# An expert-choice layer's scatter with the expert's output stationary, and its sum turned back by TensorE

## The chip, the cores and the metric

One kernel on one core of a Trainium2 chip computes eight layers over 32 sequences of 256 tokens with 128 features. The metric is the time of one execution on the device, in microseconds (us), as the median of several runs.

The engines, as the profile calls them: PE multiplies matrices and writes to PSUM (its weight loads are shown as PEld), DVE and ACT work on vectors and can read PSUM, POOL (GpSimd) here only copies and hands out semaphore credits, SP starts transfers. A matmul has a stationary operand, which a weight load puts into the array, and a moving one, whose columns stream past it.

## What is computed

The change touches the last stage of an expert-choice layer, which runs twice, as `ffn_f` and `ffn_h`, each time on all 32 sequences:

```python
def _L1_ffn_ref(x, gate_w, w1, w2):
    n, t, d = x.shape                       # 32, 256, 128
    k = int(EXPERT_CAP * t / NUM_EXPERTS)   # 64 tokens for each of 8 experts
    probs = softmax(x @ gate_w)
    g, m = top_k(transpose(probs, (0, 2, 1)), k)
    xin = x[m]                              # each expert's tokens
    h = gelu(einsum('nekd,edf->nekf', xin, w1))
    h = einsum('nekf,efd->nekd', h, w2)
    weighted = g[..., None] * h
    out = zeros((n * t, d), float32).at[flat_idx].add(weighted)
    return out.astype(bfloat16)             # x = x + out
```

The sum of the experts' outputs is rounded to bf16 before it is added to x.

## The kernel before

`expert_choice_ffn` first picks the tokens in two earlier stages. They leave, for each token and expert, the slot that the token has in the expert's list (`slot_all`) and its weight (`p_all`). The stage that the change touches then does gather and scatter as matmuls with 0/1 matrices. The expert weights lie in SBUF throughout, and the stage has no transfers of its own.

A loop of 16 turns (`turns`) takes two sequences (s = 0, 1) a turn. Within a turn, for each expert e of eight:

- `expand(e)` on PE: four matmuls (128 x 128, moving 128) give the hidden layer in `H[e % 2]`; ACT makes the Gelu of it (L1781) into `h`. A table load precedes the first Gelu of each turn.
- `turn(e)` on PE: two transposes of `selp`, the 0/1 selection times the weights, into `TR`; DVE copies that to `selT` (L1823).
- `contract(e)` on PE: four matmuls into `Y[e % 2]`; DVE copies the result to `yd` (L1835). Rows 0 to 63 of `yd` are the expert's 64 tokens of sequence 0, rows 64 to 127 those of sequence 1.
- `scatter(e)` on PE (L1750): the expert's outputs are added to the tokens they belong to, in PSUM, `O[s]` for sequence s.

f32 matmuls show as two passes each in the trace. The order on PE is written out by hand, with a lag: in step e come expand(e), turn(e), contract(e-1), scatter(e-2). The work for the next turn is put in between. In step 7, after turn(7), `gather(0)` (L1708) multiplies the normalised tokens of the next turn's sequence 0 with its selection (two matmuls, moving 512, into the one buffer `G`); in step 8, after scatter(5) and ahead of contract(7), `gather(1)` does it for sequence 1. It waits until ACT has copied `G` to `xin` (`take(0)`, L1772); `take(1)` follows.

At the end of a turn ACT casts `O[0]` and `O[1]` to bf16 in `ob` (L1787, L1788), behind both takes. DVE multiplies the next turn's selection with the weights (`weigh`, L1807, four operations), then adds `ob` to x and takes statistics (`residual`, L153 and L156) for both sequences. The next turn's expand(0) on PE waits for take(1) and for `weigh`; its scatter(0) waits until the casts have emptied `O`. On DVE the next turn's copies of `selT` stand behind the residual, and turn(1) waits for the first of them, since `TR` is one buffer.

All engines run their instructions in order; a semaphore wait holds up what is behind it on the engine. At the start of the stage POOL gives the credits that let the first waits pass.

Of the kernel before, what the change touches and what calls it, by code (L numbers as in the profile page):

```python
# [14 lines left out]
BF16 = mybir.dt.bfloat16  # L15
# [4 lines left out]
P = 128  # L20
D = 128
T = 256
# [126 lines left out]
def residual(sh, vec, c, i, y, done):  # L149


    x = sh.x[:, bass.ds(2 * i, 2), :]
    n = c.mark(vec.tensor_tensor(x, x, y, ALU.add))  # L153
    c.need(n)
    for k in range(2):
        ins = vec.bn_stats(sh.stats[:, bass.ds(2 * i + k, 1), :], sh.x[:, bass.ds(2 * i + k, 1), :])  # L156
    if done is not None:
        ins.then_inc(done.sem, 1)
# [1427 lines left out]
def expert_choice_ffn(sh, w, name):  # L1586
# [7 lines left out]
    nc, NE, NS = sh.nc, 8, sh.seqs  # L1594
# [6 lines left out]
    with ExitStack() as ctx:  # L1601
# [69 lines left out]
        with Stage(nc, name) as st:  # L1671
# [2 lines left out]
            xin = st.sb("xin", [P, 2, NE, KEEP])  # L1674
            selT, h = st.sb("selT", [P, 3, T]), st.sb("h", [P, 2, HC * P])
            yd = st.sb("yd", [P, 3, D])
            ob = st.sb("ob", [P, 4, D], BF16)
            G, TR = st.ps("gather_ps", 512), st.ps("selT_ps", 512)
            H = [st.ps("h0_ps", 512), st.ps("h1_ps", 512)]
            Y = [st.ps("y0_ps", 512), st.ps("y1_ps", 512)]  # L1680
# [6 lines left out]
            down, down_sb = st.semaphore("down", NE, True), st.semaphore("down_sb", NE, True)  # L1687
            turned, turned_sb = st.semaphore("turned", NE, True), st.semaphore("turned_sb", NE, True)
            scattered = st.semaphore("scattered", NE, True)
            rounded, out_read = st.semaphore("rounded", 1, True), st.semaphore("out_read", 1, True)  # L1690

            def prev(eng, sig, i, m):
                if m > 0:
# [4 lines left out]
            with nc.Block() as block:  # L1698

                @block.gpsimd  # L1700
                def _(pool):
                    st.give_credits(pool)

                @block.tensor
                def _(pe):
                    def gather(s):
                        for k in range(2):
                            ins = pe.matmul(G[:], xhat[:, 2 * s + k, :], sel[:, 2 * s + k].rearrange("p e c -> p (e c)"),  # L1708
                                            start=(k == 0), stop=(k == 1))
                        ins.then_inc(gathered.sem, 1)  # L1710

                    pe.wait_ge(sel_ready.sem, 1)
                    gather(0)
                    pe.wait_ge(gathered_sb.sem, 1)
                    gather(1)
                    with pe.Fori(0, turns) as i:
                        pe.wait_ge(gathered_sb.sem, gathered_sb.now(i))
                        pe.wait_ge(selp_ready.sem, selp_ready.now(i))

                        def expand(e):  # L1720
                            prev(pe, gelu_done, i, e - 1)
                            for m in range(HC):
                                w0 = (e * HC + m) * P
                                ins = pe.matmul(H[e % 2][:, P * m:P * m + P], w["F_w1"][:, w0:w0 + P], xin[:, :, e, :], start=True, stop=True)  # L1724
                            ins.then_inc(up.sem, 1)

                        def turn(e):
                            prev(pe, turned_sb, i, e)
                            for k in range(2):
                                ins = pe.transpose(TR[:, P * k:P * k + P], selp[:, k, e].rearrange("p s c -> p (s c)"), sh.c("ident"))  # L1730
                            ins.then_inc(turned.sem, 1)

                        def contract(e):
                            pe.wait_ge(gelu_done.sem, gelu_done.now(i, e + 1))
                            prev(pe, down_sb, i, e - 1)
                            for m in range(HC):
                                w0 = (e * HC + m) * P
                                ins = pe.matmul(Y[e % 2][:, 0:D], h[:, e % 2, P * m:P * m + P], w["F_w2"][:, w0:w0 + P], start=(m == 0), stop=(m == HC - 1))  # L1738
                            ins.then_inc(down.sem, 1)

                        def scatter(e):
                            pe.wait_ge(down_sb.sem, down_sb.now(i, e + 1))
                            pe.wait_ge(turned_sb.sem, turned_sb.now(i, e + 1))
                            if e == 0:
                                pe.wait_ge(rounded.sem, rounded.last(i))
                            for k in range(2):
                                for s in range(2):
                                    r = slice(64 * s, 64 * s + 64)

                                    ins = pe.matmul(O[s][:, P * k:P * k + P], selT[r, e % 3, P * k:P * k + P], yd[r, e % 3, :],  # L1750
                                                    start=(e == 0 and k == 0), stop=(e == NE - 1), skip_group_check=True)
                            ins.then_inc(scattered.sem, 1)

                        for e in range(NE + 2):
                            if e < NE:
                                expand(e)
                                turn(e)
                            if e == NE - 1:
                                pe.wait_ge(sel_ready.sem, i + 2)
                                gather(0)  # L1760
                            if e == NE:
                                pe.wait_ge(gathered_sb.sem, 2 * i + 3)
                                gather(1)
                            if 1 <= e <= NE:
                                contract(e - 1)
                            if e >= 2:
                                scatter(e - 2)

                @block.scalar
                def _(act):  # L1770
                    def take(s):
                        act.copy(xin[:, s].rearrange("p e c -> p (e c)"), G[:]).then_inc(gathered_sb.sem, 1)  # L1772

                    for s in range(2):
                        act.wait_ge(gathered.sem, s + 1)
                        take(s)
                    with act.Fori(0, turns) as i:
                        for e in range(NE):
                            act.wait_ge(up.sem, up.now(i, e + 1))
                            prev(act, down, i, e - 1)  # L1780
                            act.activation(h[:, e % 2, :], H[e % 2][:], ACT.Gelu_apprx_tanh).then_inc(gelu_done.sem, 1)  # L1781
                        for s in range(2):
                            act.wait_ge(gathered.sem, 2 * i + 3 + s)
                            take(s)
                        act.wait_ge(scattered.sem, scattered.now(i))
                        act.wait_ge(out_read.sem, out_read.last(i))
                        act.copy(ob[:, 0:2, :].rearrange("p k d -> p (k d)"), O[0][:, 0:T])  # L1787
                        act.copy(ob[:, 2:4, :].rearrange("p k d -> p (k d)"), O[1][:, 0:T]).then_inc(rounded.sem, 1)  # L1788

                @block.vector  # L1790
                def _(vec):
# [24 lines left out]
                    with vec.Fori(0, turns) as i:  # L1816
                        c.restart()
                        vec.wait_ge(out_read.sem, out_read.last(i))
                        for e in range(NE + 1):
                            if e < NE:  # L1820
                                vec.wait_ge(turned.sem, turned.now(i, e + 1))
                                prev(vec, scattered, i, e - 2)
                                vec.tensor_copy(selT[:, e % 3, :], TR[:, 0:T]).then_inc(turned_sb.sem, 1)  # L1823
                            if e == 1:
                                vec.wait_ge(gathered.sem, gathered.now(i))
                                vec.wait_ge(selp_ready.sem, selp_ready.now(i))
                                normalise(i + 1)
                            if 2 <= e < 6:
                                ins = select(i + 1, e - 2)
                                if e == 5:  # L1830
                                    ins.then_inc(sel_ready.sem, 1)
                            if e:
                                vec.wait_ge(down.sem, down.now(i, e))
                                prev(vec, scattered, i, e - 3)
                                vec.tensor_copy(yd[:, (e - 1) % 3, :], Y[(e - 1) % 2][:, 0:D]).then_inc(down_sb.sem, 1)  # L1835
                        vec.wait_ge(sel_ready.sem, i + 2)
                        weigh(i + 1)
                        vec.wait_ge(rounded.sem, rounded.now(i))
                        for s in range(2):
                            residual(sh, vec, c, 2 * i + s, ob[:, 2 * s:2 * s + 2, :], out_read if s else None)  # L1840


def expert_choice_ffn_first(sh, w):
# [937 lines left out]
```

## Time and profile before

| | us |
|---|---|
| median of three runs | 5498.88 |
| lowest and highest | 5494.19, 5499.66 |
| the profiled execution | 5494.24 |
| its span in the trace | 5492.5 |
| a turn, `ffn_f` or `ffn_h`, clock 1.00 throughout | 28.6 |
| a turn with a mean clock of 0.94 | 29.3 to 29.5 |

The loop of `ffn_f` runs from 3265.9 to 3727 us of the span, that of `ffn_h` from 5009.5 to 5474. In the timeline each row is a run of like instructions on one engine: start, length, engine, line, operation, output and inputs, shape, how many, and in brackets how long the engine sat idle before it and what ended that. PEclk is the share of the full TensorE clock that was granted: 0.5 is 1.2 GHz and 1.0 is 2.4 GHz.

### The profile page before, as it was taken

What the parts mean: (1) busy time and instruction counts of PE and PEld (TensorE: products, weight loads), DVE (VectorE), ACT (ScalarE), POOL (GpSimd) and SP (SyncE); (2) the same over time, 40 slices, a digit from 0 to 9 for tenths busy, and PEclk for the clock granted to TensorE, in tenths of its full rate; (3) what the DMA queues carried; (4) which work ended last, traced back from release to release, by engine and by line L of the source; (5) the groups of instructions that cost most, each with busy time, mean ns of one, the idle gap of its engine ahead of it and who ended that gap; (6) DMA issues with size and microseconds to landing.
All of it is one profiled execution on the core that took longest, in us unless ns stands there. A gap on an engine that the chain in (4) does not pass through costs nothing. (4 is left out here: it accounts for less than half of the span.)

```text
span 5492.5 us, 144028 instructions
## 1 busy us (share of the span) xinstructions
PE 4771.3 (87%) x57896; PEld 3195.2 (58%) x57960; DVE 3351.3 (61%) x6470; ACT 2030.0 (37%) x3674; POOL 511.3 (9%) x458
## 2 busy tenths in 40 slices
PE   5999959989959999999999969997787888866997
PEld 2555524546625558888888847774444444435776
DVE  4555568878868865555555554444666666665443
ACT  2444434446634444444444432221222222223222
POOL 2444400002200000000000000000111111110000
PEclk9999979999979999999999989998999998988999
DMA  2000013320024430000000000000000000000001
GB/s 79 0 0 0 0 48 76 78 44 0 0 48 80 81 69 0 0 0 0 0 0 0 0 1 0 0 0 19 20 20 20 20 20 20 20 11 1 0 0 31
DMA packets 72579, 111.06 MB, mean 20 GB/s; under 512 B 7280, under 2 KB 36176, under 8 KB 71888
## 3 DMA queue, kind: packets, MB, share of 16 engines
q1 hardware_dynamic: 71552, 105.63, 8.8%
q8 instruction: 273, 4.47, 0.3%
q10 hardware_dynamic: 720, 0.67, 0.0%
q14 instruction: 34, 0.28, 0.0%
HBM read 82.07 MB, written 4.72 MB: 16 GB/s over the span
## 5 line engine op out<-in xcount | busy, mean ns | idle before, releaser
L1547 DVE SCALAR_TENSOR_TENSOR large_f<-large_qk_ps,large_e 128x512 f32<-128x512 f32 x257 | 177.8, 692 | 437.5 <-ACT large_e L1507 437.5
L1394 PE MATMUL large_o_ps<-large_v,large_A 128*128 128x65 f32 x3072 | 395.6, 278 | 4.1
L1394 PEld LDWEIGHTS large_o_ps<-large_v,large_A 128*128 128x128 f32 x3072 | 362.1, 191 | 38.3 <-issue 10.8
L499 ACT ACTIVATE latent_probs<-latent_ring 128x1024 f32<-128x1024 f32 x192 | 186.1, 1021 | 222.0 <-PE latent_ring L386 222.0
L1558 DVE TENSOR_TENSOR large_A<-large_scores,large_mask 128x768 f32<-128x768 f32 x256 | 242.9, 949 | 7.3 <-PE large_scores L1394 7.3
L584 DVE TENSOR_REDUCE latent_part<-latent_ring 128x8 f32<-128x1024 f32 x132 | 154.9, 1215 | 148.8 <-PE latent_ring L362 148.8
L2018 PE MATMUL delta_wide_bank<-delta_xT,delta_wtap 128*128 128x512 f32 x408 | 218.7, 667 | 28.8 <-DVE delta_outs L2400 19.2
L1394 PE MATMUL large_scores<-large_f 64*128 64x256 f32 (+1 forms) x2048 | 238.2, 349 | 0.0
L1505 ACT ACTIVATE large_neg<-large_qk_ps 128x512 f32<-128x512 f32 x257 | 153.4, 597 | 217.6 <-PE large_qk_ps L1394 217.6
L1394 PEld LDWEIGHTS large_scores<-large_f 64*128 64x128 f32 x2048 | 181.3, 186 | 86.1 <-issue 74.3
L1516 ACT COPY large_yT<-large_yT_ps 128x256 f32<-128x256 f32 x256 | 95.3, 372 | 357.1 <-PE large_yT_ps L1455 357.1
L1724 PE MATMUL ffn_h_h_ps<-ffn_h_xin,weights_in_turn 128*128 128x128 f32 x1024 | 153.8, 296 | 27.3 <-DVE ffn_h_selp L1807 26.5
L542 POOL TENSOR_SCALAR_AFFINE_SELECT latent_probs<-latent_probs 128x1024 f32<-128x1024 f32 x128 | 142.3, 1136 | 346.2 <-ACT latent_probs L499 344.6
L1724 PE MATMUL ffn_f_h_ps<-ffn_f_xin,weights_in_turn 128*128 128x128 f32 x1024 | 149.2, 290 | 27.3 <-DVE ffn_f_selp L1807 26.5
L1507 ACT ACTIVATE large_e<-large_neg 128x512 f32<-128x512 f32 x257 | 161.8, 630 | 8.0
L1394 PE MATMUL large_qk_ps<-large_xT,large_wqp 128*128 128x256 f32 x514 | 156.5, 386 | 1.6 <-DVE large_f L1547 1.1
L1724 PEld LDWEIGHTS ffn_h_h_ps<-ffn_h_xin,weights_in_turn 128*128 128x128 f32 x1024 | 133.0, 203 | 41.4 <-issue 31.7
L408 PEld LDWEIGHTS latent_out_ps<-latent_probs,latent_v_pad 128*32 128x32 f32 x3072 | 95.8, 109 | 102.5 <-POOL latent_probs L542 76.1
L1823 DVE COPY ffn_h_selT<-ffn_h_selT_ps 128x256 f32<-128x256 f32 x128 | 54.4, 425 | 165.3 <-PE ffn_h_selT_ps L1730 160.2
L1823 DVE COPY ffn_f_selT<-ffn_f_selT_ps 128x256 f32<-128x256 f32 x128 | 54.4, 425 | 164.4 <-PE ffn_f_selT_ps L1730 158.1
L1394 PE MATMUL large_qk_ps<-large_xT,large_wkp 128*128 128x256 f32 x514 | 153.3, 380 | 0.0
L2018 PEld LDWEIGHTS delta_chain_bank<-delta_Q,delta_Vt 32*32 32x32 f32 x8192 | 85.0, 107 | 116.2 <-issue 114.9
(499 smaller groups left out, 11198.3 us busy)
## 6 DMA issues: line engine op xcount, KB each, us to landing
ffn_b_gB<-ffn_b_route SPq DMA_DIRECT2D x16, 2048.0 KB, 15.4
ffn_d_gB<-ffn_d_route SPq DMA_DIRECT2D x16, 2048.0 KB, 15.3
delta_prod<-delta_v_f SPq DMA_DIRECT2D x272, 70.0 KB
weights_in_turn<-F_w_dram SPq DMA_DIRECT2D x2, 2048.0 KB, 11.0
out_dram<-x SPq DMA_DIRECT2D x1, 4096.0 KB, 15.9
consts<-const_dram ACTq DMA_DIRECT2D x1, 514.5 KB, 3.8
weights_in_turn<-B_w1T_dram SPq DMA_DIRECT2D x1, 512.0 KB, 3.6
weights_in_turn<-B_w3T_dram SPq DMA_DIRECT2D x1, 512.0 KB, 4.3
```

The source lines that it names most:

```text
L408: ins = pe.matmul(O[32 * (g % 4):32 * (g % 4) + 32, at:at + 128], v_pad[s][:, tk, GROUPS * SLOT * t + SLOT * g:GROUPS * SLOT * t + SLOT * ...
L499: act.activation(probs[u][:, 8 * p:8 * p + 8, :], pair(T_SLOT[u][p]), ACT.Exp, scale=SCALE).then_inc(expd.sem, 1)
L542: pool.affine_select(at, at, [[0, 8], [1, P]], ALU.is_ge, 0.0, base=0, channel_multiplier=-1).then_inc(masked.sem, 1)
L584: ins = vec.tensor_reduce(out, pair(S_SLOT[u][p]).rearrange("p (j r) t -> p j r t", r=4), AX.X, ALU.max)
L1394: return pe.matmul(out, lhsT, rhs, start=start, stop=stop, **k)
L1505: act.activation(neg[:, p % 2, :], QK[:], ACT.Relu, scale=-1.0).then_inc(neg_ready.sem, 1)
L1507: act.activation(e[:, p % 2, :], neg[:, p % 2, :], ACT.Exp, scale=-1.0).then_inc(elu_in.sem, 1)
L1547: vec.scalar_tensor_tensor(f[:, p % 2, :], QK[:], 0.0, e[:, p % 2, :], ALU.max, ALU.add).then_inc(f_ready.sem, 1)
L1558: vec.tensor_tensor(A[:, p % 2].rearrange("p a (b t) -> p a b t", b=3), S[:, 1024 * (p % 2):1024 * (p % 2) + 1024].rearrange("p (a b t) -> ...
L1724: ins = pe.matmul(H[e % 2][:, P * m:P * m + P], w["F_w1"][:, w0:w0 + P], xin[:, :, e, :], start=True, stop=True)
L1823: vec.tensor_copy(selT[:, e % 3, :], TR[:, 0:T]).then_inc(turned_sb.sem, 1)
L2018: return pe.matmul(out, lhsT, rhs, start=start, stop=stop, skip_group_check=True)
```

## The change

The scatter's operands change places: the expert's output `yd` is stationary and the selection `selT`, with all 256 tokens, moves. So an expert takes two matmuls instead of four, and the sum comes out with features on partitions and tokens along the free dimension, in columns 0 to 255 of `O[s]`. ACT casts it to bf16 as before. Four bf16 matmuls with an identity (`turn_out`) then turn it back into columns 256 to 511 of `O[s]`, and DVE adds it to x from PSUM. POOL makes the identity at the start of the stage, ahead of the credits.

The order at the end of a turn changes with it. On PE, gather(1) moves from between scatter(5) and contract(7) to behind scatter(7), and turn_out follows it. On ACT the casts now stand between the two takes. scatter(0) waits for the residual to have read `O`; the residual waits for turn_out.

```diff
-            ob = st.sb("ob", [P, 4, D], BF16)
+            ob, identb = st.sb("ob", [P, 2, T], BF16), st.sb("identb", [P, P], BF16)
...
                 def _(pool):
+                    pool.tensor_copy(identb[:], sh.c("ident")).then_inc(identb_ready.sem, 1)
                     st.give_credits(pool)
...
+                    pe.wait_ge(identb_ready.sem, 1)
                     pe.wait_ge(sel_ready.sem, 1)
...
                             if e == 0:
-                                pe.wait_ge(rounded.sem, rounded.last(i))
-                            for k in range(2):
-                                for s in range(2):
-                                    r = slice(64 * s, 64 * s + 64)
-
-                                    ins = pe.matmul(O[s][:, P * k:P * k + P], selT[r, e % 3, P * k:P * k + P], yd[r, e % 3, :],
-                                                    start=(e == 0 and k == 0), stop=(e == NE - 1), skip_group_check=True)
+                                pe.wait_ge(out_read.sem, out_read.last(i))
+                            for s in range(2):
+                                r = slice(64 * s, 64 * s + 64)
+                                ins = pe.matmul(O[s][:, 0:T], yd[r, e % 3, :], selT[r, e % 3, :], start=(e == 0), stop=(e == NE - 1), skip_group_check=True)
                             ins.then_inc(scattered.sem, 1)
+
+                        def turn_out():
+                            pe.wait_ge(rounded.sem, rounded.now(i))
+                            for s in range(2):
+                                for k in range(2):
+                                    ins = pe.matmul(O[s][:, T + P * k:T + P * k + P], ob[:, s, P * k:P * k + P], identb[:], start=True, stop=True, skip_group_check=True)
+                            ins.then_inc(out_ps.sem, 1)
...
-                            if e == NE:
-                                pe.wait_ge(gathered_sb.sem, 2 * i + 3)
-                                gather(1)
                             if 1 <= e <= NE:
                                 contract(e - 1)
                             if e >= 2:
                                 scatter(e - 2)
+                        pe.wait_ge(gathered_sb.sem, 2 * i + 3)
+                        gather(1)
+                        turn_out()
...
-                        for s in range(2):
-                            act.wait_ge(gathered.sem, 2 * i + 3 + s)
-                            take(s)
+                        act.wait_ge(gathered.sem, 2 * i + 3)
+                        take(0)
                         act.wait_ge(scattered.sem, scattered.now(i))
-                        act.wait_ge(out_read.sem, out_read.last(i))
-                        act.copy(ob[:, 0:2, :].rearrange("p k d -> p (k d)"), O[0][:, 0:T])
-                        act.copy(ob[:, 2:4, :].rearrange("p k d -> p (k d)"), O[1][:, 0:T]).then_inc(rounded.sem, 1)
+                        act.copy(ob[:, 0, :], O[0][:, 0:T])
+                        act.copy(ob[:, 1, :], O[1][:, 0:T]).then_inc(rounded.sem, 1)
+                        act.wait_ge(gathered.sem, 2 * i + 4)
+                        take(1)
...
-                        vec.wait_ge(rounded.sem, rounded.now(i))
+                        vec.wait_ge(out_ps.sem, out_ps.now(i))
                         for s in range(2):
-                            residual(sh, vec, c, 2 * i + s, ob[:, 2 * s:2 * s + 2, :], out_read if s else None)
+                            residual(sh, vec, c, 2 * i + s, O[s][:, T:2 * T].rearrange("p (k d) -> p k d", k=2), out_read if s else None)
```

## Rows read from the trace of the kernel before

**Rows 1.** The page: span, busy time of the engines, granted clock in 40 slices.

```profile
span 5492.5 us, 144028 instructions
PE 4771.3 (87%) x57896; PEld 3195.2 (58%) x57960; DVE 3351.3 (61%) x6470; ACT 2030.0 (37%) x3674; POOL 511.3 (9%) x458
...
PEclk9999979999979999999999989998999998988999
```

**Rows 2.** Busy time by turn: stretch, length, PE, PEld, DVE, ACT, POOL; clock, DMA.

```profile
3294.48:3323.09 28.61, 26.18 (x216) 22.25 (x217) 12.89 (x35) 7.77 (x13) 0.00 (x0) 1.00 0.00 0
3323.09:3352.37 29.28, 27.51 (x216) 23.84 (x217) 12.90 (x35) 7.88 (x13) 0.00 (x0) 0.94 0.00 0
...
5009.52:5039.05 29.53, 27.77 (x216) 23.97 (x217) 11.32 (x29) 7.92 (x13) 0.00 (x0) 0.94 0.01 2
...
5385.06:5414.47 29.41, 27.64 (x216) 23.86 (x217) 12.91 (x35) 7.88 (x13) 0.00 (x0) 0.94 0.00 0
```

**Rows 3.** Timeline of a boundary between two full-clock turns, scatter(5) to contract(0).

```profile
5235.58 0.52 PEld L1750 LDWEIGHTS ffn_h_o_ps<-ffn_h_yd,ffn_h_selT 64*128 64x128 f32 x8
...
5236.23 1.98 PE L1708 MATMUL ffn_h_gather_ps<-ffn_h_sel,ffn_h_xhat 128*128 128x512 f32 x4
...
5238.05 1.05 PE L1738 MATMUL ffn_h_y_ps<-weights_in_turn,ffn_h_h 128*128 128x128 f32 x8
...
5238.25 0.59 ACT L1772 COPY ffn_h_xin<-ffn_h_gather_ps 128x512 f32<-128x512 f32 x1 [2.87 <-PE ffn_h_gather_ps L1708]
5239.03 0.98 PEld L1750 LDWEIGHTS ffn_h_o_ps<-ffn_h_yd,ffn_h_selT 64*128 64x128 f32 x16
...
5239.14 0.29 DVE L1835 COPY ffn_h_yd<-ffn_h_y_ps 128x128 f32<-128x128 f32 x1 [3.16 <-PE ffn_h_y_ps L1738]
5239.35 2.49 DVE L1807 TENSOR_TENSOR ffn_h_selp<-ffn_h_sel,ffn_h_p_all 128x512 f32<-128x512 f32 x4
...
5240.59 0.38 ACT L1788 CAST ffn_h_ob<-ffn_h_o_ps 128x256 bf16<-128x256 f32 x1
5241.76 0.42 DVE L153 TENSOR_TENSOR x<-x,ffn_h_ob 128x256 bf16 x1
...
5241.97 1.15 PE L1724 MATMUL ffn_h_h_ps<-ffn_h_xin,weights_in_turn 128*128 128x128 f32 x8 [1.77 <-DVE ffn_h_selp L1807]
...
5243.32 0.52 DVE L156 BATCH_NORM_STATS2 stats<-x  x2
5244.35 0.42 DVE L1823 COPY ffn_h_selT<-ffn_h_selT_ps 128x256 f32<-128x256 f32 x1 [0.51 <-DVE stats L156]
...
5244.83 0.44 PE L1730 MATMUL ffn_h_selT_ps<-consts,ffn_h_selp 128*128 128x128 f32 x2 [0.60 <-DVE ffn_h_selT L1823]
...
5245.17 1.16 PE L1738 MATMUL ffn_h_y_ps<-weights_in_turn,ffn_h_h 128*128 128x128 f32 x8
```

**Rows 4.** Timeline: expand(0) of a turn with a mean clock of 0.94.

```profile
5125.73 2.01 PE L1724 MATMUL ffn_h_h_ps<-ffn_h_xin,weights_in_turn 128*128 128x128 f32 x8 [1.77 <-DVE ffn_h_selp L1807]
```

**Rows 5.** Timeline of PE in the large attention layer: scores, and what follows.

```profile
2203.43 0.93 PE L1394 MATMUL large_scores<-large_f 64*128 64x256 f32 x8
2204.29 0.44 PE L1394 MATMUL large_o_ps<-large_v,large_A 128*128 128x65 f32 x2
```

**Rows 6.** Timeline: take(1), expand(0) and contract(0) of the first turn of `ffn_f`.

```profile
3265.05 0.58 ACT L1772 COPY ffn_f_xin<-ffn_f_gather_ps 128x512 f32<-128x512 f32 x1 [3.87 <-PE ffn_f_gather_ps L1708]
...
3265.86 1.15 PE L1724 MATMUL ffn_f_h_ps<-ffn_f_xin,weights_in_turn 128*128 128x128 f32 x8 [0.85 <-ACT ffn_f_xin L1772]
...
3269.05 0.38 PE L1738 MATMUL ffn_f_y_ps<-weights_in_turn,ffn_f_h 128*128 128x128 f32 x1 [0.71 <-ACT ffn_f_h L1781]
```

**Rows 7.** Line L352, bf16 matmuls of the first layer: count, ns min/median/max, starts, shape.

```profile
L352 PE MATMUL latent_ring<-latent_negb,latent_identb x200: 376/379/634, 57.6 to 682.8; 128*128 128x512 bf16 x100
```

**Rows 8.** Line L153, the residual's addition, columns as before: large attention, read from PSUM.

```profile
L153 DVE TENSOR_TENSOR x<-x,large_y_ps x32: 410/410/411, 2091.5 to 3195.5; 128x256 f32 x32
```

**Rows 9.** Line L1388, a copy on POOL of one 128 x 128 tile.

```profile
L1388 POOL COPY large_mask<-consts x1: 290/290/290, 2034.7 to 2034.7; 128x128 f32<-128x128 f32 x1
```

More of the change, by code:

```diff
@@ L1689, in expert_choice_ffn @@
             scattered = st.semaphore("scattered", NE, True)
-            rounded, out_read = st.semaphore("rounded", 1, True), st.semaphore("out_read", 1, True)
+            rounded, out_ps, out_read = st.semaphore("rounded", 1), st.semaphore("out_ps", 1), st.semaphore("out_read", 1, True)
+            identb_ready = st.semaphore("identb_ready", 1)
             def prev(eng, sig, i, m):
```

## The prediction

> **What bounds the kernel now.** I read the page first: TensorE (PE) is busy 87% of a span of 5492.5 us [rows 1], a share over many stages, so only the two expert-choice layers (`ffn_f`, `ffn_h`) count here. Next, busy time by turn: a turn of the loop over `turns` takes 28.61 us where the granted clock is 1.00 [rows 2]. 30 of the 32 turns can be measured so, from one expand(0) to the next (the last of each layer has no next): 22 take 28.6, eight take 29.28 to 29.53 with a mean clock of 0.94 (rows 2 have the first and the last of the eight). One of the eight, at 5009.52, is the first turn of `ffn_h` and slow from its entry; the last turn of `ffn_h` has a slow expand(0) too. That leaves eight of the 30 boundaries between turns.
>
> Then one boundary between two full-clock turns in the timeline [rows 3]. PE runs without idle time up to scatter(7), which ends near 5240.2. Then it sits idle 1.77 us, until DVE has written `selp` (L1807). The chain behind that idle time: gather(1) from 5236.23 to 5238.05, contract(7), the copy of yd(7) at 5239.14, four weighing operations from 5239.35 to 5241.84, expand(0) at 5241.97. gather(1) stands on this chain though nobody needs it before the next turn. Inside a turn, PE is the bound.
>
> In a slow turn the same boundary ends with expand(0) at the lower of the two clock levels, 1.2 instead of 2.4 GHz: eight passes in 2.01 us [rows 4] against 1.15 [rows 3], right behind 1.77 us of idle PE in either.
>
> **Part one: the scatter.** Each expert had four matmuls of 64 rows and 128 moving columns, executed as eight passes (f32 takes two). Now there are two matmuls of 256 columns, four passes. The columns streamed are the same. What matters is whether the halves of the rows still run beside each other. Before: from the first weight load to the next work on PE, 5235.58 to 5236.23, 0.65 us for eight passes; contract's eight passes over all rows take 1.05. So the scatter runs in four pairs. For 64 rows with 256 columns the near row is large_scores: eight passes, per half two of 256 and two of 128 columns, written half after half as the new scatter is. They take 0.86 us from 2203.43 to 2204.29 [rows 5]. A pass of 256 columns is 0.21 (gather's four of 512 columns take 1.82 less 0.11 for the first load [rows 3]), one of 128 is 0.11. Paired: 0.11 load + 2 x 0.21 + 2 x 0.11 + 0.1 drain = 0.85. Unpaired it would be 1.5. So the new scatter is 0.11 + 2 x 0.21 + 0.1 drain = 0.63 to 0.64: 0.01 less than before, 0.05 us in a turn for scatters 0 to 4, and the sixth moves the boundary by 0.01. Half the weight loads go, but they were under the passes anyway.
>
> Here the Trainium skill speaks for more. "TensorE: Matmul & The Clock Gate", Part 3 (the mechanism, what overlaps), says that a weight load overlaps running matmuls only when its row group differs. By that rule each pass would pay for its load, and halving the loads would give the large gain of the last rival below. The row speaks against it: contract's passes, all on the full rows, follow each other at 0.11 us (1.05 for eight, drain included), no longer than their streaming.
>
> **Part two: gather(1) behind scatter(7).** After scatter(5) PE now goes straight to contract(7). New boundary, from the times of rows 3:
> - contract(7) starts at 5236.22. 0.98 from its first pass to scatter(6)'s load (5238.05 to 5239.03), and 0.11 for a first load that is no longer hidden (eight passes behind such a load take 1.16 at 5245.17, here 1.05): 1.09, scatter(6) at 5237.31.
> - yd(7) is copied 0.11 later, at 5237.42, and weighing ends at 5240.12 instead of 5241.84. That wait is gone from the path.
> - scatter(6) and scatter(7): 0.64 + 0.43 + 0.02 (yd(7) is just in time) = 1.09, gather(1) at 5238.40.
> - gather(1) to the start of take(1): 2.02 (5236.23 to 5238.25), the copy 0.59. From its end to expand(0) I take the first turn, where the same order stands without weighing: 3265.63 to 3265.86, 0.23 [rows 6]. Together 2.84, expand(0) at 5241.24.
>
> What is late next is therefore the copy of xin on ACT. Gain at the boundary 0.73, with the five scatters 0.78 a turn. PE's idle time there falls from 1.77 to some 0.6 us.
>
> **Part three: casts and turn_out.** The two casts (0.37 and 0.38) stay on ACT, now ahead of take(1). They end 0.77 behind the last scatter's end (5240.20 to 5240.97), here about 5239.25, and take(1) can't start before 5240.42. So they cost nothing, with 1.2 us to spare. On PE, turn_out waits for `rounded`; behind it in PE's order stands the next expand(0). rounded is there 1 us before gather(1) leaves the array (5240.22). turn_out's four bf16 passes of 128 columns have no row. Lower bound: a bf16 pass of 512 columns shows 379 ns [rows 7], of which 0.16 is drain (gather's last pass ends at 5238.21, the next starts at 5238.05), so 0.05 for 128 columns. Upper bound: the f32 pass, 0.11. I take the middle, 0.08, so 0.3 us, inside the 0.6 in which PE waits for take(1): no cost. Below nothing it can't go, since it is added work.
>
> DVE's residual now waits for turn_out: gather(1)'s end, 0.2 to 0.45 of passes and the drain put it at 5240.6 to 5240.85, against 5241.76 before. It reads PSUM instead of SBUF; large's residual of the same shape takes 410 ns from PSUM [rows 8] against 414 here, so 2.08 us as before. Behind it on DVE wait the copy of selT(0) and, through it, turn(1) and contract(0). Residual end 5242.7 to 5243.0, +0.51 +0.42 +0.06, turn(1) 0.34: contract(0) could start at 5244.05 to 5244.35. The other way to contract(0), through the table load and the Gelu, is 3.20 after expand(0) (5241.97 to 5245.17; 3.19 in the first turn, where no residual stands before it [rows 6]), so 5244.44. The cover is 0.1 to 0.4 us; each 0.1 beyond it costs 3 us in all. At the end of each layer the residual itself ends the turn: 0.85 earlier.
>
> GpSimd's copy of the identity is 0.29 us per layer (L1388's shape [rows 9]) during the first normalise and select on DVE; uncovered, 0.6 us in all.
>
> **Part four: the clock.** Eight boundaries have the slow expand(0), together 6.6 us (0.66 to 0.91 each over 28.6; the turn at 5009.52 is not counted, the last turn is taken like the one at 5385.06). With the idle time at a third I expect the clock to stay at 2.4 GHz there: behind the idle 0.60 us at 5244.83, as long as the new gap, eight passes run at full pace (1.16).
>
> **The sum.** 30 boundaries x 0.78 = 23.4, two ends 1.7: 25.1 us. With the clock's 6.6 it is 31.7. The profiled execution took 5494.24 (span 5492.5 and 1.7 around it), so 5462.5; the median of the runs shown is 4.6 higher, 5498.88, and the forecast follows it: 5467.
>
> **The rivals.**
> 1. The clock falls as often as before, since the table load's idle time (3.20 from expand(0) to contract(0)) stays and now follows another short gap. For it: the same 1.77 us of idle time brought the fall in eight boundaries and not in 22, so the length of one gap doesn't settle it alone. Then 25.1 alone: 5474.
> 2. The residual is late: turn_out is slower than 0.11 a pass, or the wait on DVE costs more. At 0.3 past its cover in 30 turns it takes 9 us: 5476.
> 3. Nothing is won at the boundary: turn_out holds expand(0) because the casts are late, or take(1) is later than reckoned by 0.75. Only the scatters' 0.01 remain, some 2.6 us: 5496. The 1 us of spare time speaks against it. A clock that falls at every boundary (22 more x 0.85 = 18.7 us against 25.1) would give much the same, 5492.
> 4. Slower: the row halves no longer run beside each other, because a matmul of 256 columns holds the array before the second half is issued. Then each scatter takes two more passes of 0.21, 0.43 us, and 256 of them 110 us: 5577. It decides from 0.12 us per scatter on (31.7 / 256), a bit over a quarter of the overlap lost. large_scores speaks against it; its shape and its order are the same.
> 5. Much faster: weight loads were not hidden in the scatter, and each half now has two fewer of 0.11: 0.21 x 256 = 55 us more, 5412. The 0.65 us of eight passes leave no room for that.
>
> **How the numbers follow.** The forecast, 5467 give or take 6, has 0.64; rival 1 0.15, rival 2 0.08, rival 3 0.07, rival 4 0.04, rival 5 0.02. The range takes in the forecast, rivals 1 and 2 and the bounds of turn_out: 5457 to 5481. Faster by over 0.2% (11 us, about what a measurement of this kernel can tell from no change): 0.64 + 0.15 + 0.08 + 0.02 = 0.89. Same: 0.07. Slower: 0.04.
>
> **What the profile after would show.** Turn length 27.8 at clock 1.00; a scatter of four passes in 0.64; PE's idle time before expand(0) about 0.6 us and ended by ACT's xin (L1772's copy) instead of DVE's selp; weighing done 1.1 us before expand(0); residual from about 5240.8 on the scale of rows 3, ahead of expand(0); contract(0) still 3.20 behind expand(0); no turn but a layer's first with a clock of 0.94. I am wrong if the scatter's passes of the two halves stand one behind another, if the idle time is ended by turn_out's wait, or if the turn length stays above 28.3.

## The result and the profile after

The changed kernel takes 5414.7 us (median of four runs, 5407.0 to 5420.1); the kernel before, run beside it, 5499.3 (5494.2 to 5503.3). The ratio is 0.9838, with a 95% interval of 0.9826 to 0.9851. That is 85 us less where 32 were forecast, and 42 us under the low end of the range. The profiled execution took 5414.85, with this page (span; busy time, share and instructions of each engine; granted clock in 40 slices; the queue that brings instructions: packets, MB, share):

```profile
span 5413.1 us, 142274 instructions
PE 4760.4 (88%) x57064; PEld 3131.7 (58%) x57064; DVE 3353.4 (62%) x6470; ACT 2029.4 (37%) x3674; POOL 511.8 (9%) x460
PEclk9999979999979999999999989999999999987999
q8 instruction: 273, 4.47, 0.3%
```

The turns, as in [rows 2]: three consecutive stretches of `ffn_f` (the first one cut 1.1 us behind expand(0)'s first pass), then two full turns of `ffn_h`. Columns: stretch and length, busy time and count of PE, PEld, DVE, ACT and POOL, granted clock, DMA share, GB/s.

```profile
3269.00:3296.63 27.63, 27.01 (x185) 21.29 (x185) 11.60 (x29) 7.84 (x13) 0.00 (x0) 0.96 0.01 1
3296.63:3324.44 27.81, 26.69 (x188) 20.77 (x189) 12.98 (x34) 7.77 (x13) 0.00 (x0) 1.00 0.00 0
3324.44:3352.26 27.82, 26.70 (x189) 20.78 (x189) 12.98 (x34) 7.77 (x13) 0.00 (x0) 1.00 0.00 0
5170.65:5198.47 27.82, 26.69 (x189) 20.78 (x189) 12.99 (x34) 7.77 (x13) 0.00 (x0) 1.00 0.00 0
5337.55:5365.36 27.81, 26.69 (x188) 20.77 (x189) 12.99 (x34) 7.77 (x13) 0.00 (x0) 1.00 0.00 0
```

A turn takes 27.81 instead of 28.61 us, and the turns of 29.28 to 29.53 at a clock of 0.94 are gone; only the first turn of each layer still has a clock of 0.94 and takes 28.73. The boundary between two turns in the timeline of after, to be held against [rows 3]:

```profile
5165.01 0.30 PEld L1751 LDWEIGHTS ffn_h_o_ps<-ffn_h_selT,ffn_h_yd 64*128 64x128 f32 x4
5165.01 0.70 PE L1751 MATMUL ffn_h_o_ps<-ffn_h_selT,ffn_h_yd 64*128 64x256 f32 x4
5165.64 1.16 PE L1741 MATMUL ffn_h_y_ps<-weights_in_turn,ffn_h_h 128*128 128x128 f32 x8
...
5167.04 2.49 DVE L1814 TENSOR_TENSOR ffn_h_selp<-ffn_h_sel,ffn_h_p_all 128x512 f32<-128x512 f32 x4
...
5167.81 1.98 PE L1710 MATMUL ffn_h_gather_ps<-ffn_h_sel,ffn_h_xhat 128*128 128x512 f32 x4
5167.93 0.37 ACT L1792 CAST ffn_h_ob<-ffn_h_o_ps 128x256 bf16<-128x256 f32 x1 [3.12 <-PE ffn_h_o_ps L1751]
...
5169.64 0.39 PE L1758 MATMUL ffn_h_o_ps<-ffn_h_identb,ffn_h_ob 128*128 128x128 bf16 x4
...
5169.84 0.59 ACT L1779 COPY ffn_h_xin<-ffn_h_gather_ps 128x512 f32<-128x512 f32 x1 [1.26 <-PE ffn_h_gather_ps L1710]
5170.19 0.42 DVE L153 TENSOR_TENSOR x<-x,ffn_h_o_ps 128x256 f32 x1 [0.66 <-PE ffn_h_o_ps L1758]
...
5170.65 1.15 PE L1727 MATMUL ffn_h_h_ps<-ffn_h_xin,weights_in_turn 128*128 128x128 f32 x8 [0.63 <-ACT ffn_h_xin L1779]
...
5173.85 0.82 PE L1741 MATMUL ffn_h_y_ps<-weights_in_turn,ffn_h_h 128*128 128x128 f32 x5
```

PE goes from scatter(7) straight into gather(1), then turn_out, then 0.63 us of idle time ended by ACT's copy of xin. The weighing on DVE (line with 2.49) is over at 5169.53, 1.1 us ahead of expand(0).

By stage, from PE's first record to its last, the two expert-choice layers fell from 521.6 to 508.8 us (`ffn_f`) and from 523.9 to 508.0 (`ffn_h`): 28.7 us. The delta layer (`delta_rule_mixer`), in which the diff changes no line, fell from 1203.4 to 1153.6: 49.8 us. Each other layer is within 1.6 us of before. PE's last record is not the end of a layer, for the residual follows it. PE's idle time from there to the delta layer, before and after:

```profile
PE delta_wide_bank L2208 <- PEq L80: 8.3, 1, 8.3
PE delta_wide_bank L2215 <- PEq L80: 7.0, 1, 7.0
```

Counted to the next layer's first PE record, or to the end of the span, the two expert-choice layers win 14.0 and 17.2 us, together 31.2. Here is the delta layer as one stretch, before and then after (columns as above):

```profile
3732.70:4936.00 1203.30, 947.03 (x30066) 517.91 (x30066) 759.18 (x1144) 303.91 (x569) 156.61 (x54) 0.92 0.08 20
```
```profile
3720.20:4873.80 1153.60, 923.97 (x30066) 511.73 (x30066) 758.88 (x1144) 304.13 (x569) 156.62 (x54) 0.93 0.09 20
```

The same 30066 matmul passes, the same DVE and ACT work. PE is 23.1 us less busy (the mean clock is 0.93 against 0.92) and 26.6 us less idle. So the question for the experiments was not whether the boundary came out as reckoned; the rows answer that. It was how a change in `ffn_f` shortens a layer behind it.

The waits of PE in these two stretches point at it. Rows: engine, tile and line, what was waited for, us in total, times, longest. All rows of "issue", the time in which PE waited for nothing that the profile shows; before:

```profile
PE delta_chain_bank L2018 <- issue: 80.7, 76, 2.4
PE delta_wide_bank L2018 <- issue: 16.2, 16, 1.7
PE delta_wide_bank L2025 <- issue: 13.6, 6, 2.5
PE delta_chain_banks L2018 <- issue: 9.8, 10, 1.5
```

and after (the lines have moved by seven):

```profile
PE delta_chain_bank L2025 <- issue: 46.8, 62, 2.1
PE delta_wide_bank L2032 <- issue: 12.8, 6, 2.4
PE delta_chain_banks L2025 <- issue: 9.0, 16, 1.0
PE delta_wide_bank L2025 <- issue: 3.6, 2, 1.8
```

Together 120.3 us in 108 pauses before and 72.2 in 86 after: 48.1 us less, of which waits for other engines took some 20 back. In the timeline they are pauses inside runs of 128 like matmuls. PE in the delta layer, before:

```profile
3855.55 1.43 PE L2018 MATMUL delta_chain_bank<-delta_V,delta_N 32*32 32x32 f32 x128
3856.91 1.13 PE L2018 MATMUL delta_wide_bank<-delta_xT,G_wbr 128*128 128x512 f32 x2
3857.97 1.00 PE L2018 MATMUL delta_chain_bank<-delta_Q,delta_Vt 32*32 32x32 f32 x95
3861.24 0.47 PE L2018 MATMUL delta_chain_bank<-delta_Q,delta_Vt 32*32 32x32 f32 x33 [2.27 <-issue]
3861.64 2.84 PE L2018 MATMUL delta_wide_bank<-delta_xR,G_rw1x 128*128 128x512 f32 x6
3864.41 0.95 PE L2018 MATMUL delta_chain_bank<-delta_V,delta_N 32*32 32x32 f32 x88
3866.95 0.55 PE L2018 MATMUL delta_chain_bank<-delta_V,delta_N 32*32 32x32 f32 x40 [1.59 <-issue]
```

A run that isn't broken takes 1.43 us; the next one stops after 95 of its 128 passes for 2.27 us, the third after 88 for 1.59. In after the same kinds of runs stop at other places, here for 2.09, 1.07 and 0.35 us:

```profile
3842.83 0.26 PE L2025 MATMUL delta_chain_bank<-delta_Q,delta_Vt 32*32 32x32 f32 x6 [2.09 <-issue]
3843.02 2.84 PE L2025 MATMUL delta_wide_bank<-delta_xR,G_rw1x 128*128 128x512 f32 x6
3845.79 1.30 PE L2025 MATMUL delta_chain_bank<-delta_V,delta_N 32*32 32x32 f32 x115
3848.16 0.32 PE L2025 MATMUL delta_chain_bank<-delta_V,delta_N 32*32 32x32 f32 x13 [1.07 <-issue]
...
3852.77 0.37 PE L2025 MATMUL delta_chain_bank<-delta_Q,delta_Vt 32*32 32x32 f32 x19 [0.35 <-issue]
```

From the start of one of these pieces to the next pause PE makes 127 passes (33 + 6 + 88 before, 6 + 6 + 115 in after). Each pass has a weight load, so that is about 256 instructions, waits included.

The queue that brings instructions moved 273 packets of 16 KB (4.47 MB) in the span. The DMA view of the delta layer alone, before, shows that nearly all of them belong to it:

```profile
q8 instruction: 246, 4.03, 1.4%
```

So this layer's code, long and straight, is brought in while it runs, about one packet per 4.9 us (1203.3 / 246). The theory, formed from these rows: a packet covers 256 of PE's instructions (30066 passes and as many loads in 246 packets are 244 a packet, without the waits); how many PE instructions lie ahead of the layer decides where in its code the packets begin and end; and at some places PE catches up with them in its quick runs. The change makes PE's code in `ffn_f` some 55 instructions shorter. (One f32 matmul is four: two loads and two passes, as the scatter's PEld row x4 and PE row x4 for two matmuls show. Eight scatters lose two matmuls each, 64 instructions; turn_out adds four bf16 matmuls, 8; a wait or two come on top.) The rivals: the new order changes what the clock or the data do when the delta layer begins, or the layer begins 12 us earlier against something that runs on its own time.

### The profile page after: what moved, and what is told of

Read it like the earlier page. It is cut to its first block and busy times, and to the rows that moved or that the text cites. A ratio compares the mean times of both kernels' runs of the same rounds, so it can differ in the third digit from the quotient of the medians.

```text
span 5413.1 us, 142274 instructions
## 1 busy us (share of the span) xinstructions
PE 4760.4 (88%) x57064; PEld 3131.7 (58%) x57064; DVE 3353.4 (62%) x6470; ACT 2029.4 (37%) x3674; POOL 511.8 (9%) x460
## 3 DMA queue, kind: packets, MB, share of 16 engines
q8 instruction: 273, 4.47, 0.3%
## 5 line engine op out<-in xcount | busy, mean ns | idle before, releaser
L2025 PE MATMUL delta_wide_bank<-delta_xT,delta_wtap 128*128 128x512 f32 x408 | 208.7, 644 | 18.3 <-DVE delta_outs L2407 15.8
L1727 PE MATMUL ffn_h_h_ps<-ffn_h_xin,weights_in_turn 128*128 128x128 f32 x1024 | 146.5, 287 | 10.2 <-ACT ffn_h_xin L1779 10.2
L1788 ACT ACTIVATE ffn_h_h<-ffn_h_h_ps 128x512 f32<-128x512 f32 x128 | 74.8, 596 | 205.4 <-PE ffn_h_h_ps L1727 205.2
L1788 ACT ACTIVATE ffn_f_h<-ffn_f_h_ps 128x512 f32<-128x512 f32 x128 | 74.7, 596 | 205.4 <-PE ffn_f_h_ps L1727 205.2
```

The source lines that it names most:

```text
L2025: return pe.matmul(out, lhsT, rhs, start=start, stop=stop, skip_group_check=True)
```

## Experiments

All times below are medians; "stages" are the lengths of `ffn_f`, delta and `ffn_h` in the profiled execution, PE's first record to its last.

**The change taken apart.** First the order alone, in the kernel before:

```diff
-                            if e == NE:
-                                pe.wait_ge(gathered_sb.sem, 2 * i + 3)
-                                gather(1)
...
+                        pe.wait_ge(gathered_sb.sem, 2 * i + 3)
+                        gather(1)
...
-                        for s in range(2):
-                            act.wait_ge(gathered.sem, 2 * i + 3 + s)
-                            take(s)
+                        act.wait_ge(gathered.sem, 2 * i + 3)
+                        take(0)
...
+                        act.wait_ge(gathered.sem, 2 * i + 4)
+                        take(1)
```

> The kernel before with the move alone: gather(1) behind scatter(7) on PE, the casts between the two takes on ACT; scatter and residual as before. The turn should fall from 28.6 to 27.9 us and the clock stay at 1.00 in the turns, so the two expert-choice layers give some 28 us, as in the changed kernel (27.81 a turn). What the delta layer between them does tells the theories of its 50 us apart. Position theory (the layer's time hangs on where PE's instructions lie in the program, which this edit leaves at the same count): delta stays at 1203 us, 5469 in all. Time theory (the layer starts earlier, at another phase of the clock and of its transfers): delta may change by tens of us with any shift, 5420 to 5469.

Measured: 5464.1 us (before beside it 5497.6; ratio 0.9937, 0.9920 to 0.9953). Stages 509.7, 1204.1, 509.1. Two of its turns:

```profile
5055.08:5082.98 27.90, 26.34 (x216) 22.16 (x217) 13.00 (x35) 7.77 (x13) 0.00 (x0) 1.00 0.00 0
5082.98:5110.88 27.90, 26.34 (x216) 22.16 (x217) 13.00 (x35) 7.77 (x13) 0.00 (x0) 1.00 0.00 0
```

The order alone brings 0.71 of a turn's 0.80 us and ends the clock's falls: 26.7 us in the two layers. Counted with their ends, as above, the two layers win 30.6. It leaves PE's number of instructions as it was, and the delta layer stays at 1204.

Then the operands alone: the changed kernel with the old order.

```diff
+                            if e == NE:
+                                pe.wait_ge(gathered_sb.sem, 2 * i + 3)
+                                gather(1)
...
-                        pe.wait_ge(gathered_sb.sem, 2 * i + 3)
-                        gather(1)
                         turn_out()
...
-                        act.wait_ge(gathered.sem, 2 * i + 3)
-                        take(0)
+                        for s in range(2):
+                            act.wait_ge(gathered.sem, 2 * i + 3 + s)
+                            take(s)
...
-                        act.wait_ge(gathered.sem, 2 * i + 4)
-                        take(1)
```

> The changed kernel with gather(1) back between scatter(5) and contract(7) and both takes ahead of the casts: operands swapped and turn_out added, nothing moved. A turn should be 28.5 to 28.6 us (scatters 0.01 shorter each; turn_out inside the wait for the weighing), the clock's falls at the boundary partly gone, so the two layers give 2 to 8 us. Position theory: PE has as many instructions as in the changed kernel, so the delta layer takes 1154 us and the time is 5441 to 5447. If the delta layer's gain came from the turns being shorter or from the new order, it stays at 1203 and the time is 5491 to 5497.

Measured: 5429.7 us (0.9875, 0.9859 to 0.9892). Stages 519.2, 1145.2, 519.9; a turn is 28.55:

```profile
5008.81:5037.36 28.55, 26.58 (x188) 20.77 (x189) 12.90 (x35) 7.77 (x13) 0.00 (x0) 1.00 0.00 1
```

The time is 11 us under the 5441 to 5447 that were expected, with a delta layer of 1145 instead of 1154. So the part that wins 0.06 a turn, 6.4 us in its own two layers (8.4 with their ends), is the one that wins 58 us in the delta layer. The boundary has nothing to do with that; the shorter code may.

**The place of the code.** The changed kernel, with 14 small f32 matmuls (56 instructions) added to PE's code in an earlier stage of `ffn_f` that runs once:

```diff
                     ins.then_inc(turned.sem, 1)
+                    for _ in range(14 if name == "ffn_f" else 0):
+                        pe.matmul(ST[:, 0:32], sh.c("ident"), sh.c("ident")[:, 0:32], start=True, stop=True)
                     pe.wait_ge(placed.sem, 1)
```

They write PSUM columns that are written again later, and run while PE would wait.

> The changed kernel with 14 more f32 matmuls (56 instructions of PE, four each) in ffn_f's pick stage, where PE waits 15.7 us for DVE; they write PSUM columns that are written again later. It puts PE's instructions of the delta layer back to where they lay before, within one or two. Position theory: the delta layer takes 1203 us again, 5464 in all, with turns of 27.8 us. Any theory that lays the 50 us on the turns, the clock or the time of the start: 1154 us and 5415.

Measured: 5463.9 us (0.9942, 0.9925 to 0.9958). Stages 507.4, 1197.7, 508.4. The delta layer as a window, and then its largest row of "issue":

```profile
3719.60:4917.30 1197.70, 944.87 (x30066) 518.87 (x30066) 758.96 (x1144) 303.80 (x569) 156.64 (x54) 0.92 0.08 20
```

The row of waits:

```profile
PE delta_chain_bank L2027 <- issue: 73.6, 74, 2.7
```

14 matmuls that cost nothing where they stand lose 44 us again in a layer behind them. The layer begins at 3719.6, within 0.6 us of after's 3720.2, and takes 1198 us, not 1154; in the order alone it begins at 3720.9 and takes 1204. So neither its start time nor the new scatter decides.

The other way round: 50 such matmuls (200 instructions) in the kernel before, which puts its delta layer about where after's is, one packet of 256 further on.

> The kernel before with 50 more f32 matmuls (200 instructions) in the same place, some 11 us of PE in a wait of 15.7. The program is fetched in pieces of 16 KB (273 packets, 4.47 MB), some 256 instructions of PE each, and 200 on top of before gives the same place within a piece as the changed kernel's 56 less. Position theory: the expert-choice layers stay at 28.6 us a turn, the delta layer falls to about 1154 us, 5449 in all. Otherwise: nothing changes, 5499.

Measured: 5450.4 us (0.9914, 0.9897 to 0.9930). Stages 526.6, 1154.3, 523.3; some 5 us of the 526.6 are the pads themselves, which here don't fit into PE's wait any more. The delta layer as a window:

```profile
3740.80:4895.10 1154.30, 930.23 (x30066) 513.24 (x30066) 758.73 (x1145) 304.05 (x569) 156.59 (x54) 0.92 0.09 20
```

Its row of waits:

```profile
PE delta_chain_bank L2020 <- issue: 45.4, 56, 2.7
```

Without any of the change, the kernel before wins the same 49 us. This settles that the number of PE instructions ahead of the layer is enough.

**The period and the extremes.** After with 64 matmuls (256 instructions), with 24 (96), 32 (128) and 48 (192) of the same kind, to see whether the effect comes back after 16 KB and how far it reaches.

> The changed kernel with 64 more f32 matmuls (256 instructions of PE) in ffn_f's pick stage. Pieces theory: what counts is the place within a 16 KB piece, and 256 instructions are one whole piece: the delta layer takes 1154 us as with none, 5415 in all. If what counts is only how many instructions stand ahead of the layer, or if any addition there spoils it, it takes some 1200 us, 5460 in all.

> The changed kernel with 24 more f32 matmuls (96 instructions of PE) in the same place. No sizes from a theory of the mechanism; by the pieces theory the delta layer is somewhere between the 1145 to 1154 and the 1198 to 1204 us seen at two places, and may lie outside them. The two expert-choice layers stay at 508 us each.

> As with 96 instructions, but 128, half a piece. If the layer's time falls and rises once over a piece, this is far from the good place at 0 and the delta layer takes 1180 to 1210 us, 5440 to 5470 in all.

> As with 96 instructions, but 192, three quarters of a piece. If the layer's time falls and rises once over a piece, the delta layer takes 1145 to 1200 us, 5406 to 5461 in all.

And, to look for the best place, 6 (24 instructions), 56 (224) and 60 (240):

> The changed kernel with 6 more f32 matmuls (24 instructions of PE) in ffn_f's pick stage: the near side of the good place at 0. By the places tried (0: 1154, 56: 1198, 96: 1264 us) a straight line gives the delta layer 1173 us, 5434 in all; a place still better than 0 would show 1140 or less, 5400.

> As with 24 instructions, but 224, which is 32 before the next whole piece. By the places tried (192: 1193, 256: 1152 us) a straight line gives the delta layer 1172 us, 5434 in all; a place better than 0 would show 1140 or less, 5400.

> As with 24 instructions, but 240, which is 16 before the next whole piece. A straight line gives the delta layer 1162 us, 5424 in all; a place better than 0 would show 1140 or less, 5400.

All together, by the place of the code (instructions added to after's; the kernel before and the order alone stand at about 56, before with 200 at about 0):

| place | kernel | delta layer, us | whole, us | ratio to before, 95% |
|---|---|---|---|---|
| 0 | after | 1153.6 | 5414.7 | 0.9826 to 0.9851 |
| 0 | operands alone | 1145.2 | 5429.7 | 0.9859 to 0.9892 |
| 0 | before + 200 | 1154.3 | 5450.4 | 0.9897 to 0.9930 |
| 24 | after + 24 | 1147.7 | 5409.2 | 0.9820 to 0.9853 |
| 56 | after + 56 | 1197.7 | 5463.9 | 0.9925 to 0.9958 |
| 56 | before | 1203.4 | 5499.3 | 1 |
| 56 | order alone | 1204.1 | 5464.1 | 0.9920 to 0.9953 |
| 96 | after + 96 | 1263.9 | 5536.9 | 1.0042 to 1.0094 |
| 128 | after + 128 | 1291.7 | 5554.7 | 1.0071 to 1.0130 |
| 192 | after + 192 | 1193.0 | 5458.4 | 0.9912 to 0.9958 |
| 224 | after + 224 | 1175.7 | 5439.6 | 0.9866 to 0.9899 |
| 240 | after + 240 | 1157.9 | 5424.6 | 0.9835 to 0.9869 |
| 256 | after + 256 | 1151.6 | 5419.5 | 0.9826 to 0.9883 |

(In the whole times from 192 on, up to 9 us are pads that no longer hide in `ffn_f`.) At 256 the delta layer is back where it is at 0 (its largest row of "issue" is 44.6 us, in after 46.8), and kernels with different scatters agree at one place within 10 us. Between the places the time follows no simple curve: at 128 the delta layer was expected at 1180 to 1210 us, at 24 at 1173 by a straight line, and both were missed. The place 128 is the worst of those tried and makes the changed kernel some 1% slower than the one before; its delta layer as a window:

```profile
3719.50:5011.20 1291.70, 974.66 (x30066) 532.99 (x30066) 762.05 (x1144) 304.15 (x569) 156.66 (x54) 0.89 0.08 18
```

And its largest row of waits:

```profile
PE delta_chain_bank L2027 <- issue: 117.4, 87, 2.8
```

Against after it has 50.7 us more of busy PE (the mean clock falls to 0.89) and, with its three smaller rows, 170 us of "issue" against 72.

The version with 24 instructions has the lowest median, 5409.2, but its runs (5406.4 to 5416.9) and after's (5407.0 to 5420.1) overlap; no version was shown to beat the changed kernel.

**Where the pauses stand.** The traces of these runs answer what a pause waits for. Number all of PE's recorded instructions from the delta layer's first one, and take the layer's first quarter (some 15300 of 61031). Before, every pause there stands 114 or 115 instructions behind a multiple of 256. In after it is 169 or 170, which is 55 more; with 56 instructions added to after it is 113 or 114, with 128 added 41 or 42; in before + 200 it is 170 or 171. The pauses move with the pads, one instruction for one, in every run.

They also go with the packets. In the 13 profiles, 1266 of the layer's 1280 pauses end 1.2 to 2.1 us behind the end of an instruction packet, where an instant picked at random would do so in one case of five. The 2.27 us before 3861.24, for example, end behind a packet that ran from 3858.88 to 3859.93. (Six pauses of a run, the rows of L2025 before and of L2032 after, stand at the same instruction whatever the pads, behind a packet too; 13 of the 14 others are one pause of 1.7 us near the layer's end, the same in every run.) So the pauses that move are PE waiting for its next 256 instructions. A run of 128 small matmul passes uses 256 up in 1.43 us, and no two packets start less than 3.0 us apart in the profiles of before and after.

## Why the prediction was wrong, step by step

**The failed step is the sum.** It counted 30 boundaries, two ends and the clock, all in the layers that the diff changes, and set the rest of the span at nothing without saying what holds it still. The edit that the prediction costed at 0.05 us a turn, half the matmuls of the scatter, also moved all of PE's code behind it by some 55 instructions. Of the 79.4 us between the two profiled executions (5494.24 and 5414.85), 31.2 lie in the layers of the sum, their ends included, and 49.8 are that missing term; the layers ahead of them took 1.6 longer. Nothing in [rows 1] to [rows 9] bears on it, because the rows were all taken from the layers of the change, or looked up elsewhere for the price of one instruction.

The two rows that would have carried the term were there to read in the trace of before: 246 of 273 instruction packets in one layer, and 120 us of "issue" in it. The Trainium skill ("Runtime: NRT & Kernel Launch", section "Instruction fetch mechanics") says that an engine's code is refilled in blocks of 16 KiB, 256 instructions, and that crossing such a boundary is mostly hidden. The trace agrees with the first (4.47 MB in 273 packets; 1153.6 us at place 0 and 1151.6 at 256). On the second it differs: there are 108 pauses to 246 packets before and 86 in after, and between the best place and the worst lie 146.5 us (1145.2 and 1291.7).

How large could one have made the term, blind? Its sign couldn't be told. The 120 us of "issue" are the idle time that a better place could win at most (the clock's share comes on top), and no row bounds the loss; the worst place measured is 88 us longer than before (1291.7 - 1203.4). That the change landed on a good place, and not on one like 128, is luck. A range of 5457 to 5481 was too narrow for a kernel in which one layer pauses 108 times with nothing to wait for.

**The rivals.** Rival 5, unhidden weight loads, gave 5412, and the kernel took 5414.7. It is wrong all the same. It needed 0.21 us less in each scatter; the scatter in after runs from 5165.01 to 5165.64, 0.63 us, as forecast (0.63 to 0.64), and 0.65 before. Rival 4 (5577) falls by the same row: the halves still run beside each other. Rivals 1 to 3 fall by the windows and the boundary above.

**The steps that held.** Turn 27.81 us, forecast 27.8. PE's idle time ahead of expand(0) 0.63, forecast 0.6, ended by xin. Gain of the order 0.71 (order alone), forecast 0.73 less 0.01; of the scatters 0.06, forecast 0.05 and 0.01. turn_out at no cost: its four passes take 0.39 with the drain, between gather(1) and the end of the copy of xin. Residual 0.46 us ahead of expand(0) (5170.19), forecast 0.4 to 0.6. contract(0) 3.20 behind expand(0), forecast 3.20. The clock stays at 1.00 in all turns but the first of each layer.

**The size of the sum.** 31.7 us forecast, 31.2 measured, from a layer's first PE record to the next layer's (or the end of the span). The 30 boundaries bring 24.1 (0.80 or 0.81 each; 23.4 forecast), the two ends 0.90 each (1.7 in all forecast), the clock's eight falls the 6.6 of the forecast. Against them stand 0.9, for the first expand(0) of `ffn_f` now meets the lower clock (its turn takes 28.73), and 0.4 that the two layers lose ahead of their first expand(0), which were not traced further. Compared at one place of the code, the change is worth 5497.6 - 5463.9 = 33.7 us (before against after + 56), or 5450.4 - 5414.7 = 35.7 at the other place, less the 5 of pads in it: 31 to 34 us, where the prediction said 31.7.

**What stays open.** Why one place is better than another. The pauses fall mostly into the runs of 32 x 32 matmuls, which use up 256 instructions fastest, so where a block begins inside such a run should matter; that is argued, and the length of a pause was not worked out from the place. What the pauses do to the clock is open too. From after to after + 128 "issue" grows from 72 to 170 us and the clock falls from 0.93 to 0.89, but in between they don't go together: at 192 the clock is 0.93 with 119 us of "issue", before it is 0.92 with 120, and in after + 24 the layer is 6 us shorter than in after, with 83 us of "issue" against 72 and a clock of 0.94. Pads at another point of the program were not tried.

## What to carry to other kernels

Before summing a change from its own stages, look for stretches that fetch their code while running (instruction packets by stretch, "issue" pauses inside runs of like instructions), and if the change alters the number of instructions ahead of one, put that stretch's swing into the range. Judge two versions at the same place of the code: pad the shorter one with idle instructions until the untouched stage has its old length, and what is left is the change. A time that fits a rival says nothing for it until the row that the rival needs is seen.

## What the runs showed of the hardware

- In the delta layer, PE's time depends on the number of PE instructions ahead of it, with a period of 256: from 1145 to 1292 us for the same 30066 passes, 2.7% of the whole kernel. The layer brings in 246 packets of 16 KB (before); in its first quarter PE's pauses stand 256 instructions, or a multiple of that, apart, and 1266 of 1280 in all runs end 1.2 to 2.1 us behind a packet.
- TensorE's clock fell at eight of 30 boundaries behind 1.77 us of idle PE. It fell at none of the later turns behind 0.85 us (order alone), or behind two gaps of 0.75 and 0.64 us with four bf16 passes between them (operands alone), 1.39 us of idle time together.
